# Last expert layer: gates spread by transfers from DRAM, and the norms, logits and gates ahead of it staged by quarters of tokens

## What was changed

- Each quarter of tokens goes through bias, output norm, residual, token norm, turn, logits and gates by itself. The first two biases are added inside the attention; the first quarter's gates are made before the others' norms are finished; the turns and logits of the later quarters stand between the first and second products.
- The gates of a quarter are turned in f32 by one transpose (no bf16 parts), copied to SBUF, stored to DRAM, and read back by eight transfers, each of which writes the gates of one expert and 1024 tokens to all 128 partitions (512 KB). The multiplication reads them in SBUF. `spread`, its selecting matrices and the split of the output bias into bf16 parts are gone; the bias is one f32 product for each half of tokens.
- GpSimd and ScalarE do roots and squares in the order z0, z1, t0, z2, z3, t1, t2, t3 (z: output norm, t: token norm).

```diff
+        gb = [big[:, 8192 + 1024 * k:8192 + 1024 * (k + 1)] for k in range(4)] + \
+            [wide[:, 1024 * k:1024 * (k + 1)] for k in range(4)]
+        gates_out = msg[0:QT * NE1, 0:2 * NQ * P].bitcast(F32).rearrange("p (k n) -> p k n", k=NQ)
+        gates_d = nc.dram_tensor("gates_dram", (NQ, NE1, QT * P), F32, kind="Internal").ap()
+        logits = PS[:, 3:5, 0:NE1 * NT // 2].rearrange("p h (i e) -> p h i e", e=NE1)
+        gates_turned = PS[0:QT * NE1, 3, 2 * P:3 * P]
+        def turned_bank(q):
+            return PS[:, (0, 6, 5, 6)[q], :]
+        def ranks_at(p):
+            return 4 if p == 0 else 0
...
 # sync
+            def gates_round(k):
+                sp.wait_ge(sem("gates_copied"), k + 1)
+                sp.dma_start(gates_d[k, :, :].rearrange("e (r n) -> (e r) n", n=P), gates_out[:, k, :])\
+                    .then_inc(sem("gates_stored"), 16)
+                sp.wait_ge(sem("gates_stored"), 16 * (k + 1))
+                for e in range(NE1):
+                    if k >= 1:
+                        sp.wait_ge(sem("h1_gated"), PAIR * (k - 1) + 4 * (e + 1))
+                    G = NE1 * k + e
+                    if G >= 3:
+                        sp.wait_ge(sem(f"gates_in{G % 3}"), 16 * (G // 3))
+                    sp.dma_start(gb[e], gates_d[k, e:e + 1, :].broadcast_to([P, QT * P])).then_inc(sem(f"gates_in{G % 3}"), 16)
+                    if e == 0:
...
+                        for h in range(2):
+                            sp.dma_start(gT[gate_rows(h), 512 * k:512 * (k + 1)], gates_d[k, :, 512 * h:512 * (h + 1)])\
+                                .then_inc(sem("gate_rows_in"), 16)
+
+            gates_round(0)
             for p in range(4):
+                if p + 1 < NQ:
+                    gates_round(p + 1)
                 sp.wait_ge(sem("y_made"), p + 1)
...
 # gpsimd
-            inverse_roots("ln3r", 1.0, RMS_EPS)
-            inverse_roots("ln4", 1.0 / C, LN_T_EPS)
+            for kind, q in (("z", 0), ("z", 1), ("t", 0), ("z", 2), ("z", 3), ("t", 1), ("t", 2), ("t", 3)):
+                if kind == "z":
+                    inverse_roots("z", q, 1.0, RMS_EPS)
+                else:
+                    inverse_roots("t", q, 1.0 / C, LN_T_EPS)
...
 # scalar
-            squares("ln3r")
-            squares("ln4")
-            for q in range(NQ):
+            def token_copy(q):
                 act.wait_ge(sem("xq_turned"), q + 1)
-                nc.scalar.copy(xq[:, 512 * q:512 * (q + 1)], hidden_bank(q)).then_inc(sem("xq_made"), 1)
+                nc.scalar.copy(xq[:, 512 * q:512 * (q + 1)], turned_bank(q)).then_inc(sem("xq_made"), 1)
...
             def turned_gates(k):
                 act.wait_ge(sem("g_turned"), k + 1)
-                for h in range(2):
-                    ins = nc.scalar.copy(gT[gate_rows(h), 512 * k:512 * (k + 1)], gates_turned(k, h))
-                ins.then_inc(sem("gT_made"), 1)
-
+                nc.scalar.copy(gates_out[:, k, :], gates_turned).then_inc(sem("gates_copied"), 1)
+
+            squares("z", 0)
+            squares("z", 1)
+            squares("t", 0)
+            squares("z", 2)
+            squares("z", 3)
+            token_copy(0)
+            squares("t", 1)
             gate_exp(0)
             for m in range(8 * NE1 * NH1):
                 hidden_gelu(m)
-                if m == 3:
+                if m == 0:
                     turned_gates(0)
+                elif m == 3:
+                    token_copy(1)
+                    squares("t", 2)
+                elif m == 5:
+                    squares("t", 3)
+                elif m == 9:
+                    token_copy(2)
+                elif m == 15:
+                    token_copy(3)
                 p, i = m // PAIR, m % PAIR
-                if i == 20 and p + 1 < NQ:
+                if i == 20 + ranks_at(p) and p + 1 < NQ:
                     gate_exp(p + 1)
-                if m >= PAIR and i == 3:
-                    turned_gates(p)
+                if i == 26 + ranks_at(p) and p + 1 < NQ:
+                    turned_gates(p + 1)
...
 # tensor
-            def spread(G):
-                if G >= 1:
-                    pe.wait_ge(sem("h1_gated"), 4 * G)
-                for h in range(2):
-                    n, k = tokens_chunk(4 * G + h)
-                    pe.wait_ge(sem("gT_made"), n // 2 + 1)
-                    mm(PS[:, 3 + h, :], pick[gate_rows(h), k // NH1, :], gates_of(n), start=True, stop=True)\
-                        .then_inc(sem("g_spread"), 1)
...
+            turn_tokens(0)
+            logits_for(0)
             for m in range(RING):
-                if m == 4:
+                hidden1(m)
+                if m == 3:
+                    turn_tokens(1)
                     turn_gates(0)
-                elif m == 6:
-                    spread(0)
-                hidden1(m)
+                elif m == 7:
+                    logits_for(1)
+                elif m == 9:
+                    turn_tokens(2)
             for G in range(M1 // 4):
...
                 pe.wait_ge(sem("h1_gated"), 4 * G + 4)
-                if 4 * G + 4 < M1:
-                    spread(G + 1)
                 for m in range(4 * G, 4 * G + 4):
                     second1(m)
                 for m in range(4 * G + RING, min(4 * G + RING + 4, M1)):
                     hidden1(m)
-                if G % NE1 == 5 and G // NE1 + 1 < NQ:
+                if G == 0:
+                    turn_tokens(3)
+                elif G == 1:
+                    logits_for(2)
+                elif G == 3:
+                    logits_for(3)
+                if G % NE1 == 3 + ranks_at(G // NE1) // 4 and G // NE1 + 1 < NQ:
                     turn_gates(G // NE1 + 1)
...
 # vector
+            pixel_attention("c1", 1, between1)     # between1 adds the bias of quarters 0 and 1
+            add_attention1(0)
+            biased(2)
+            biased(3)
+            scaled(0)
+            add_attention1(1)
...
             gate_input(0)
+            scaled(1)
             gate_weights(0)
-            gate_parts(0)
-            logits_in(1)
+            add_attention1(2)
+            add_attention1(3)
+            scaled(2)
...
             for m in range(8 * NE1 * NH1):
                 dve.wait_ge(sem("h1_gelu"), m + 1)
-                dve.wait_ge(sem("g_spread"), 2 * (m // 4) + m % 2 + 1)
+                p, i = m // PAIR, m % PAIR
+                dve.wait_ge(sem(f"gates_in{m // 4 % 3}"), 16 * (m // 12 + 1))
                 h = rings[m % RING]
-                V.tensor_tensor(h, h, PS[:, 3 + m % 2, :], ALU.mult).then_inc(sem("h1_gated"), 1)
-                p, i = m // PAIR, m % PAIR
+                V.tensor_tensor(h, h, gb[i // 4][:, 512 * (m % 2):512 * (m % 2 + 1)], ALU.mult).then_inc(sem("h1_gated"), 1)
                 if p >= 1 and i == 12:
                     last_sum(p - 1)
+                if m == 1:
+                    scaled(3)
+                elif m == 3:
+                    logits_in(1)
+                elif m == 11:
+                    logits_in(2)
+                elif m == 17:
+                    logits_in(3)
                 if p + 1 < NQ:
-                    if i < NE1:
-                        rank_column(p + 1, i)
...
+                    j = i - ranks_at(p)
+                    if 0 <= j < NE1:
+                        rank_column(p + 1, j)
+                    elif j == NE1:
+                        gate_input(p + 1)
+                    elif j == 15:
+                        gate_weights(p + 1)
```

More of the change, by code:

```diff
@@ L179, in metaformer @@
         w2_0 = sb("w2_0", [HID0, NE0, C])
-        b2x3 = sb("b2x3", [3 * NE1, C])
-        b2s = sb("b2s", [C + 3 * NE1, 3, C], BF16)
+        b2r = sb("b2r", [C + NE1, C])
         rsc = sb("rsc", [P, 2, 512])
@@ L228, in metaformer @@
         ob = big[:, 4096:6144]
-        gT = wide[0:C + 3 * NE1, 6144:7168].bitcast(BF16)
+        gT = wide[0:C + NE1, 6144:8192]
+        gb = [big[:, 8192 + 1024 * k:8192 + 1024 * (k + 1)] for k in range(4)] + \
+            [wide[:, 1024 * k:1024 * (k + 1)] for k in range(4)]
         keys = sb("keys", [P, GC * (1 + REST)])
@@ L322, in half_rows @@
             return slice(C * h, C * (h + 1))
-        def rounds_before(stage):
-            return NQ * ("ln3r", "ln4").index(stage)
         def chunks_before(stage):
@@ L408, in _ @@
             for dst, src in (
-                (b2x3[0:NE1, :], b2_1), (b2x3[NE1:2 * NE1, :], b2_1), (b2x3[2 * NE1:, :], b2_1),
+                (b2r[gate_rows(0), :], b2_1), (b2r[gate_rows(1), :], b2_1),
                 (wg[0:C, :], Wg), (wg[C:P, :], Wg), (bgb[:, :], row(bg)),
@@ L415, in _ @@
                 n += 1
-            assert n == 31
+            assert n == 30
             sp.wait_ge(sem("keys_copied"), 2)
@@ L455, in _ @@
             sp.wait_ge(sem("table_d_out"), 16)
-            sp.wait_ge(sem("weights_split"), 1)
-            for tile in (pick, b2s):
```

(158 more changed lines are left out.)

13 lines of the change are left out of this document (1 added, 12 removed).

## What the kernel has to compute

```python
def rmsnorm(x, g):
    inv = jax.lax.rsqrt(jnp.sum(x * x, axis=1, keepdims=True) + 1e-12)
    return x * inv * (g * x.shape[1] ** 0.5)[None, :, None, None]
...
def _L1_ffn_ref(x, Wg, bg, W1, b1, W2, b2):
    xf = x.reshape(-1, D)
    gate_logits = xf @ Wg + bg
    top_w, top_i = jax.lax.top_k(gate_logits, TOP_K)
    top_w = jax.nn.softmax(top_w, axis=-1)
    w_dense = jnp.sum(jax.nn.one_hot(top_i, E, dtype=xf.dtype) * top_w[..., None], axis=1)
    out = jnp.zeros_like(xf)
    for e in range(E):
        h = jax.nn.gelu(xf @ W1[e] + b1[e], approximate=False)
        out = out + w_dense[:, e:e + 1] * (h @ W2[e] + b2[e])
    return out.reshape(B, L, D)
...
x = x + _L1_conv_ref(_ln_c(x), ...)        # ends in rmsnorm(out, g_out)
t = _to_tokens(x)
t = t + _L1_ffn_ref(_ln_t(t), ...)
```

## Baseline

| what | value |
|---|---|
| time, median of 3 runs | 687.03 us (686.54 to 687.94) |
| profiled execution, its own time | 687.49 us |
| profiled execution, span | 685.7 us |
| TensorE busy | 524.0 us (76%) |
| VectorE busy | 493.2 us (72%) |
| ScalarE busy | 255.6 us (37%) |
| GpSimd busy | 180.8 us (26%) |
| mean granted TensorE clock | 0.783 |
| DMA | 14.66 MB, mean 21 GB/s |
| gate multiplications (L1972) | 128 at 683 ns |
| first products (L1210) | 256 records at 634 ns |

### Its profile

One profiled execution on the slowest core, in us unless ns is written; L12 is line 12 of the kernel. 1 busy time (PEld: TensorE's weight loads), 2 busy tenths in 40 slices (PEclk: granted clock), 3 DMA queues, 4 the chain that ended last, 5 costly groups with the idle time before them and its releaser, 6 DMA issues.

```text
span 685.7 us, 10437 instructions
## 1 busy us (share of the span) xinstructions
PE 524.0 (76%) x3792; PEld 332.3 (48%) x3792; DVE 493.2 (72%) x1299; ACT 255.6 (37%) x623; POOL 180.8 (26%) x228
## 2 busy tenths in 40 slices
PE   2669878568889988987865417557827999999996
PEld 1436545355768877975554403444626333332331
DVE  4996773799479999956689598782477466666664
ACT  2443320033124234143432100435364665766652
POOL 4000000005777777777740210000062000000000
PEclk9965565655759999996785558556965999999999
DMA  8100000003211112122240013000000000000000
GB/s 221 31 1 0 1 0 15 0 1 87 25 33 25 25 25 40 24 25 36 28 37 1 3 36 60 0 1 0 2 0 1 1 0 1 15 2 16 1 15 17
DMA packets 25028, 14.66 MB, mean 21 GB/s; under 512 B 13853, under 2 KB 22260, under 8 KB 24716
## 3 DMA queue, kind: packets, MB, share of 16 engines
q1 hardware_dynamic: 20364, 12.46, 7.8%
q0 software_dynamic: 4608, 1.48, 3.9%
HBM read 12.16 MB, written 1.71 MB: 20 GB/s over the span
## 4 chain that ended last, share of the span: by engine, by line
PE 53%; DVE 33%; ACT 6%; issue 5%; DMA 1%; POOL 0%; ACTq 0%; SPq 0%; DVEq 0%; POOLq 0%
PE PS L1210 9%; PE PS L1242 8%; PE PS L1033 5%; DVE big L1671 4%; DVE big L1733 4%; PE PS L880 3%; PE PS L901 3%; PE PS L891 3%; PE PS L928 3%; PE PS L919 3%; PE PS L1047 2%; PE PS L1059 2%; PE PS L1142 2%; DVE bst L1436 2%; PE PS L1221 2%
## 5 line engine op out<-in xcount | busy, mean ns | idle before, releaser
L555 POOL DMA_INDIRECT gs<-table_s_dram,idx x144 | 148.7, 1032 | 44.0 <-issue 43.7
L1972 DVE TENSOR_TENSOR big<-big,PS 128x512 f32<-128x512 f32 x88 | 56.1, 683 | 38.1 <-PE PS L1221 36.3
L1210 PE MATMUL PS<-xq,keys 64*128 64x512 f32 x256 | 70.4, 634 | 0.7 <-ACT big L806 0.5
L1033 PE MATMUL PS<-big 128*128 128x128 fp8e4 x1024 | 63.3, 228 | 7.0 <-DVE big L1671 7.0
L806 ACT ACTIVATE big<-PS,cols 128x512 f32<-128x512 f32 x88 | 53.6, 690 | 40.0 <-PE PS L1210 39.9
L1033 PEld LDWEIGHTS PS<-big 128*128 128x128 fp8e4 x1024 | 62.4, 103 | 8.4 <-DVE big L1671 8.4
L1016 PE MATMUL PS<-big,msg 128*120 128x276 bf16 (+49 forms) x218 | 35.0, 309 | 13.7 <-DVE big L1733 13.7
L1210 PEld LDWEIGHTS PS<-xq,keys 64*128 64x128 f32 x256 | 24.3, 190 | 43.5 <-issue 21.9
L1671 DVE TENSOR_SCALAR big<-oute 128x1024 int32<-128x1024 int32 x64 | 42.2, 729 | 1.9 <-PE PS L1033 1.7
L1059 PE MATMUL PS<-w,xn 128*128 128x64 f32 x256 | 43.3, 323 | 0.0
L1242 PE MATMUL PS<-big,dst_all 128*64 128x512 f32 x176 | 42.6, 605 | 0.8 <-DVE big L1972 0.8
(11 more groups left out here) (323 smaller groups left out, 980.8 us busy)
## 6 DMA issues: line engine op xcount, KB each, us to landing
hiT<-rows_dram SPq DMA_DIRECT2D x12, 256.0 KB, 3.6
gs<-table_s_dram,idx POOLq DMA_INDIRECT x144, 2.5
big<-in_L_ffn_edge_index_dram SPq DMA_DIRECT2D x1, 2048.0 KB, 12.4
big<-rows_dram SPq DMA_DIRECT2D x6, 256.0 KB, 3.3
xq<-in_x_dram SPq DMA_DIRECT2D x2, 512.0 KB, 6.6
keys<-in_L_ffn_W_dram SPq DMA_DIRECT2D x2, 512.0 KB, 6.9
out_dram<-big SPq DMA_DIRECT2D x8, 128.0 KB, 2.5
dst_all<-in_L_ffn_W_dram SPq DMA_DIRECT2D x1, 512.0 KB, 10.3
```

The costliest lines, as they stand in the source:

```text
L555: nc.gpsimd.indirect_dma_start(gs[:, n % RB, j, :], None, table_s, bass.IndirectOffsetOnAxis(idx_s[:, c:c + 1], axis=0)).then_inc(sem(f"ro ...
L1033: ins = mm(count_acc, codes[:, 0, q, :], codes[:, 1, q, :], start=False, stop=False, skip_group_check=True)
L1210: mm(hidden_bank(m), w1_1[r, P * k:P * (k + 1)], xq[r, 512 * (n // 2):512 * (n // 2 + 1)], start=True, stop=True).then_inc(sem("h1_made"), 1)
L1972: V.tensor_tensor(h, h, PS[:, 3 + m % 2, :], ALU.mult).then_inc(sem("h1_gated"), 1)
```

## A guess before measuring

A serial prologue, then a stretch bound by TensorE. Gains of 10.2 (spreading), 0.5 (bias) and 12 us (earlier start), less 4.6, 2, 1.5 and 2 given back, make 12.6 us: 674.5 us, range 668 to 682.

## Timing with the edit

Run time went down by 3.0%.

The changed kernel takes 671.15 us (median of four executions, 661.37 to 672.65), before 687.02 us. The ratio of the comparison is 0.9696, with a 95% interval of 0.9632 to 0.9760; 0.9696 x 687.02 = 666.1 us. The kernel is faster by 20.9 us by the ratio, 15.9 us by the medians.

What follows compares the result with a forecast made beforehand.

Steps and rivals of the forecast that it cites:

- The step that failed: In the expert products' stream: turns and logits 4.6 us, VectorE's wait 2, late transfers 1.5 and half clock 2 given back.
- the spreading products are worth 0.32 us for each of 32 groups, the bias step half a microsecond more: In TensorE's expert stretch: removing gate spreading saves 10.2 us, all on the path; the shorter bias step about 0.5 us.
- the first second product comes 12 us earlier, about 32 us after the attention's end: Prologue: gates ready after about 18 us, store and first transfer 8, then four multiplications; 32 us instead of 43.8.
- turns and two quarters of logits cost TensorE 4.6 us in the stream: In TensorE's expert stream: the last token turn and two quarters of logits move in, giving back about 4.6 us.
- VectorE waits about 2 us for the last logits, and the clock costs about 2 us more: VectorE's wait costs about 2 us; gaps in the fill may leave TensorE at half clock as products start, about 2.
- the transfers just keep pace (3.4 us each), and the second quarter's gates come 1.5 us late: Gate loads: 32 transfers of 512 KB, one per 3.8 us group, just keep pace; second quarter's may be 1.5 us late.
- The forecast rival: Gate loads: transfers reading one DRAM row don't overlap, 6.9 us each, 221 us in all; kernel about 755 us; slower: 6%.

## Afterwards

### Why the prediction was right in direction and too small in size

**What was forecast and what came.** Forecast was 12.6 us less, 674.5 us with a range of 668 to 682. The median of 671.15 us lies in that range; the ratio of the comparison, 0.9696, gives 666.1 us and lies below it. In the stretch that the change touches the gain is 17.4 us (202.4 to 184.9 us from the attention's last key product to the end of the last copy). The other 3.5 us of the ratio are not shown to be the change's: in a second profile of the unaltered changed kernel the stretch was the same within 0.5 us, and its start had moved by 5.1 us.

**The main cause** is that gates no longer pass through TensorE, which bounds the expert stretch. With the gates by transfers, and all norms, turns and logits in the old order, the stretch took 191.1 us, 11.3 less than before, 10.0 of them behind the first second product; the staging by quarters adds 6.2 us to that. With the staging and the transfers kept and two unused bf16 products for each group, with VectorE's wait for them, put back on TensorE from the sixth group on, the last three quarters took 8.9 us longer (36.8, 36.8 and 31.4 us in place of 34.5, 34.5 and 27.1).

**The step that failed** is what the change was to give back in the stream of expert products: 10.1 us were forecast (4.6 for turns and logits, 2 for VectorE's wait for the last logits, 1.5 for late transfers, 2 for the clock), 4.4 us were measured. And a gain of 1.8 us at the end was missing from the sum. The steps one by one:

**Step: the spreading products are worth 0.32 us for each of 32 groups, the bias step half a microsecond more.** Right for the group, which fell from 4.1 to 3.8 us; somewhat too much for the sum. Quarters 2 and 3 fell by 2.2 us each, not by 8 x 0.32 = 2.6: the bias step is not shorter, as 0.76 us of three bf16 steps became 1.00 us of one f32 step, and the wait for ScalarE in the groups with its exponential grew from 1.7 to 2.0 us. Four quarters at 2.2 us are 8.8 us, where 10.7 were forecast.

**Missed: the coupling at the end.** The sum held no term for the last groups. A spread for the next group had to wait for this group's multiplications, as it wrote the banks they read; so VectorE could be one group ahead at most, and over the last three groups, which have no first products between them, both engines took turns. The chain of waits of the kernel before (L1210 the last first product, L1972 multiplications, L1965 the last copy):

```profile
671.13 1.11 PE PS L1210 x4
...
674.08 1.89 DVE big L1972 x3
...
677.14 1.89 DVE big L1972 x3
...
681.08 0.69 DVE big L1965
```

From the end of the last first product to the last copy it was 8.8 us before, 5.4 us after, and 8.9 us with the unused products and their wait put back. The last quarter gained 4.0 us where the others gained 2.2, so the coupling is worth 1.8 us.

**Step: the first second product comes 12 us earlier, about 32 us after the attention's end.** Right in size: it came 31.8 us after that end in place of 43.8, and 11.1 us earlier when counted from the last key product, as the biases inside the attention cost 0.9 us. The first part was right too: the gates were copied 17.9 us after the attention's end, 18 forecast. The path behind it was not. The store and the first 512 KB transfer, priced at 8 us, took 6.0 us together and landed at 526.7 us. VectorE's first multiplication at 528 us came straight behind the scaling of the third quarter's token norm, which had waited for GpSimd's root; and TensorE went from that norm's turn through four first products, the residual and the bias (528.1 to 534.4 us), at a mean granted clock of 0.56. At full clock such first products, residual and bias take 0.96, 1.02 and 1.00 us; here they took 2.01, 1.90 and 1.30. That this path came out as long as the forecast one is luck in part. "Overlap DMA with compute", the Trainium skill (DMA: Bandwidth & Descriptors, Rules for kernel authors) advises, with the wait on the semaphore placed late; here the overlap hid the load, by 1.2 us, while norms of later quarters were there to do. With the norms back in the old order VectorE was idle 9.72 us until the first load was there.

**Step: turns and two quarters of logits cost TensorE 4.6 us in the stream.** This was the term that was mis-sized most clearly. I took 1.76 us for a quarter's logits and 1.04 for a turn from rows at a granted clock of 0.50. In the stream the clock was 1.00 and they took 0.81, 0.81 and 0.59 us: 2.2 us. The work moved from a stretch at half clock into one at full clock, and so shrank by half.

**Step: VectorE waits about 2 us for the last logits, and the clock costs about 2 us more.** Right in the sum. VectorE stood 4.2 and 3.5 us at two reads of logits; TensorE waited 0.56 and 1.72 us for the multiplications behind them, 2.3 us. One group's second products then took 3.63 us in place of 1.87, at a granted clock of 0.53, which is 1.8 us more; this slow spell came after a wait and not, as forecast, when the products start. Together 4.0 us. With the two reads moved two and four tiles later the first quarter took 33.9 us in place of 36.6 to 36.8, so 2.7 to 2.9 us of them were avoidable.

**Step: the transfers just keep pace (3.4 us each), and the second quarter's gates come 1.5 us late.** Too slow a rate, and no cost. Eight transfers of 512 KB, 4.2 MB, went through in 17 us of the fill at a mean of 246 GB/s: 2.1 us each against groups of 3.8 us. From three loads, the last of which landed 10.3 us after its issue, I had taken a rate of 3.4 us each, and such a time holds the latency too. VectorE waited once for a transfer, 4.5 us at 562 us, and TensorE did not wait with it: the chain runs through its products there. The forecast rival, in which transfers of one DRAM row don't overlap and the kernel takes 755 us, falls with the same numbers. (By its own terms, 221 us in place of 131 and 12 saved at the start, it would have been 765 us.)

**The sum, then:** 11.1 us at the start, less 2.2 in quarter 1, and 2.2, 2.2 and 4.0 in the others, 17.4 with rounding. Quarter 1 gave back 4.4 us beside the 2.2 that each quarter gains, and the other quarters nothing. Its turns and logits (2.2) and its waits and slow products (4.0) are more than that, because quarter 1 of the kernel before had a loss of its own: the group with ScalarE's exponential took 5.8 us in place of 4.1 there, and after the change this wait falls into the others.

What stays open is why the code ahead of the stretch takes 475 to 482 us. Its granted clock changes at other times in every profile, 0.770 to 0.799 in the mean over the span, but no run isolated that.

### What to carry to other kernels

When TensorE bounds a pipelined stretch, moving a copying product off it pays its time in every group, and more where its PSUM banks had tied another engine to it. Price moved work at the clock of the place where it will run, not of the place where it stood. A store to DRAM and a load back (6.0 us for the first 512 KB here) cost nothing as long as the engine that needs the data has other work for that time. An instruction that waits for another engine's result holds up all that stands behind it on its own engine, so it should stand as late as its result allows; here two reads moved back gave 2.7 to 2.9 us.

### What the runs showed of the hardware that I had not expected

Loads that copy one 4 KB row of DRAM to all 128 partitions reached a mean of 337 GB/s over 5 us. The changed kernel's stretches, with PEclk (the granted clock), DMA share and GB/s at the end of each line:

```profile
526.00:531.00 5.00, 4.34 (x12) 1.51 (x10) 2.13 (x4) 4.70 (x22) 3.93 (x3) 0.59 0.92 337
531.00:536.00 5.00, 5.00 (x30) 2.35 (x28) 4.96 (x16) 1.27 (x2) 0.00 (x0) 0.73 0.92 260
```

The Trainium skill (DMA: Bandwidth & Descriptors, section Bandwidth) gives 341 GB/s for a transfer of 1 MB issued from GpSimd. The trace's best 5 us come near that, with 337 GB/s for transfers of 512 KB from SyncE, up to three of them under way; the mean over eight of them is 246 GB/s.

VectorE's multiplication cost nearly the same whether the gates lay in PSUM (683 ns) or in SBUF (687 ns), with 17 MB of loads beside the latter.

TensorE was near fully busy from 526 to 536 us, and its granted clock was still 0.59 and 0.73 there. It had been at 1.00 from 521 to 526 us, after 15 us in which it was busy 8.24 us. In the kernel before it was 0.50 to 0.51 throughout from 506 to 534 us, and 1.00 from 534.3 us on. Earlier work in the prologue does not by itself bring an early spell at full clock: with the same prologue and only the two reads of logits moved, the clock stayed at 0.50 from 506 to 526 us, with TensorE busy 18.5 of these 20 us. What decides it stays open.
